# Loading the first group's rows as two halves on two DMA queues

**Trace summary.** One profiled execution on the slowest core, in us unless ns is written; L12 is line 12 of the kernel. 1 busy time (PEld: TensorE's weight loads), 2 busy tenths in 40 slices (PEclk: granted clock), 3 DMA queues, 4 the chain that ended last, 5 costly groups with the idle time before them and its releaser, 6 DMA issues.

```text
span 157.2 us, 3051 instructions; the slowest of 8 cores (152.3 to 157.2 us)
## 1 busy us (share of the span) xinstructions
PE 143.0 (91%) x1060; PEld 127.6 (81%) x1060; DVE 111.9 (71%) x280; ACT 116.0 (74%) x401; POOL 68.6 (44%) x76
## 2 busy tenths in 40 slices
PE   6448987999999799999999999999999999999882
PEld 2137976999998699999999999999998988899441
DVE  1055887568898799989486766898789867445842
ACT  3015536589999999998899989787798996664650
POOL 1021196257461719644253735449753856012400
PEclk9975899699999999999999999999999999999999
DMA  3939980000000000000000000000000000000012
GB/s 46 155 137 180 281 306 14 2 2 4 0 0 0 0 4 0 0 2 0 4 0 0 4 0 2 2 6 0 0 0 0 4 0 0 0 4 0 4 63 67
DMA packets 3150, 5.09 MB, mean 32 GB/s; under 512 B 608, under 2 KB 1760, under 8 KB 3136
## 3 DMA queue, kind: packets, MB, share of 16 engines
q1 hardware_dynamic: 2704, 4.38, 10.4%
q10 hardware_dynamic: 432, 0.53, 1.7%
HBM read 4.38 MB, written 0.52 MB: 31 GB/s over the span
## 4 chain that ended last, share of the span: by engine, by line
PE 69%; DMA 9%; DVE 7%; ACT 6%; issue 5%; POOL 1%; SPq 1%; DVEq 0%; ACTq 0%; POOLq 0%
PE bank L368 16%; PE bank L311 12%; PE bank L312 11%; PE bank L313 11%; PE bank L405 7%; DMA w_qk<-wkT 5%; PE bank L443 5%; ACT probs L684 4%; DMA mask_u<-mask 3%; PE bank L318 2%; DVE kv L859 2%; PE bank L486 1%; PE bank L513 1%; PE bank L499 1%; DVE pt_lo L907 1%
## 5 line engine op out<-in xcount | busy, mean ns | idle before, releaser
L1155 POOL TENSOR_TENSOR probs<-probs,rsum 128x512 f32<-128x512 f32 x32 | 33.2, 1042 | 49.4 <-DVE rsum L902 49.2
L684 ACT ACTIVATE probs<-bank,neg_max 128x128 f32<-128x128 f32 x128 | 45.9, 393 | 3.3 <-DVE neg_max L895 3.3
L368 PE MATMUL bank<-kvT,tT 128*128 128x128 f32 x256 | 33.9, 278 | 0.6 <-DVE tT L881 0.5
L368 PEld LDWEIGHTS bank<-kvT,tT 128*128 128x128 f32 x256 | 31.9, 193 | 2.0 <-issue 0.6
L684 ACT ACTIVATION_READ_ACCUMULATOR probs<-bank,neg_max 128x1 f32 x128 | 29.8, 233 | 0.0
L667 ACT ACTIVATE tT<-bank 128x512 f32<-128x512 f32 x28 | 17.3, 619 | 9.7 <-PE bank L313 9.5
L907 DVE TENSOR_TENSOR pt_lo<-bank,pt_hi 128x512 fp32r<-128x512 f32 x32 | 21.5, 678 | 1.7 <-ACT pt_hi L690 1.6
L895 DVE TENSOR_REDUCE neg_max<-bank 128x4 f32<-128x512 f32 x32 | 22.1, 690 | 0.8
L311 PE MATMUL bank<-latT_hi,a_hi 128*128 128x256 f32 x64 | 20.9, 327 | 0.9 <-DVE latT_lo L865 0.9
L890 DVE TENSOR_TENSOR bank<-bank,mask_add 128x256 f32<-128x256 f32 x32 | 13.6, 425 | 10.4 <-PE bank L368 10.3
L690 ACT ACTIVATE pt_hi<-bank 128x512 fp32r<-128x512 f32 x32 | 20.0, 641 | 0.2 <-PE bank L405 0.2
(11 more groups left out here) (101 smaller groups left out, 280.0 us busy)
## 6 DMA issues: line engine op xcount, KB each, us to landing
w_qk<-wqT ACTq DMA_DIRECT2D x2, 256.0 KB, 7.8
raw<-kv_in SPq DMA_DIRECT2D x2, 256.0 KB, 7.1
w_qk<-wkT SPq DMA_DIRECT2D x2, 256.0 KB, 8.4
w_vo<-wvT SPq DMA_DIRECT2D x1, 512.0 KB, 6.7
w_vo<-wo SPq DMA_DIRECT2D x1, 512.0 KB, 8.6
raw<-kv_in SPq DMA_DIRECT2D x1, 512.0 KB, 9.5
x<-x_in SPq DMA_DIRECT2D x1, 512.0 KB, 9.6
out<-raw SPq DMA_DIRECT2D x3, 128.0 KB, 1.9
```

The lines of the kernel that those rows point to most:

```text
L368: mm = pe.matmul(sc_bank[h][:, n * P:(n + 1) * P], tT[:, g % 2, k, 2 * c:2 * c + 2, :].rearrange("p h q -> p (h q)"), kvT[:, g % 2, k, :], ...
L684: mm = act.activation(probs[:, e, c, :], sc_bank[h][:, n * P:(n + 1) * P], ACT.Exp, bias=neg_max[:, e, c:c + 1], accum_out=sums[:, e, c:c ...
L1155: pool.tensor_tensor(v, v, rsum[:, s % 2, HB * h:HB * (h + 1)].unsqueeze(2).to_broadcast([P, HB, KV]), ALU.mult).then_inc(probs_done, 1)
```

**Starting point.**

| | before |
|---|---|
| time, median of 3 runs | 157.52 us (156.93 to 158.4) |
| profiled execution, its own time | 159.1 us |
| its span on the slowest core (core 2) | 157.2 us (the cores: 152.3 to 157.2) |
| TensorE busy / ScalarE / VectorE / GpSimd | 91% / 74% / 71% / 44% |
| the chain that ended last, by share | PE 69%, DMA 9%, DVE 7%, ACT 6%, issue 5% |
| loads in that chain | key weights 5%, mask 3% |

**Reference program.**

```
xn = layernorm(x)
feat = layernorm(ctx) * gm + bm;  lat = layernorm(xn) * gl + bl
kv = concat(feat, lat)                       # 64 + 64 rows of 128
q, k, v = lat @ Wq * SCALE, kv @ Wk, kv @ Wv # 16 heads of 64
x = x + tanh(g_xattn) * (softmax(q k^T, masked) v) @ Wo
x = x + tanh(g_ffn) * (gelu(layernorm(x) @ U1 @ V1 + b1) @ U2 @ V2 + b2)
```

**Patch.** The load of the first group's rows becomes two loads of 64 partitions (128 KB each). One is the first of the SP queue, the other the first of the ScalarE queue; the weights follow on both. VectorE waits for both loads.

```diff
         def _(sp):
-            sp.dma_start(raw[:, 0:GB, :], kv_in[:, 0:GB, :]).then_inc(raw_in[0], 16)
+            sp.dma_start(raw[0:DH, 0:GB, :], kv_in[0:DH, 0:GB, :]).then_inc(raw_in[0], 16)
             for n in range(2):
                 pairs = slice(NC // 2 * n, NC // 2 * (n + 1))
                 sp.dma_start(w_qk[:, 1, pairs, :], wkT[:, pairs, :]).then_inc(wqk_in[n], 16)
...
+            act.dma_start(raw[DH:P, 0:GB, :], kv_in[DH:P, 0:GB, :]).then_inc(raw_in[0], 16)
             for n in range(2):
                 pairs = slice(NC // 2 * n, NC // 2 * (n + 1))
                 act.dma_start(w_qk[:, 0, pairs, :], wqT[:, pairs, :]).then_inc(wqk_in[n], 16)
...
             def statistics(g):
-                dve.wait_ge(raw_in[RAW_OF[g]], 16)
+                dve.wait_ge(raw_in[RAW_OF[g]], 32 if g == 0 else 16)
```

**Estimate beforehand.** The prediction took a chain of dependent steps at the start, not a busy engine, as the bound. Of 0.7 to 1.3 us gained at the second statistics it passed on 1.0 us: 157.5 - 1.0 = 156.5 us, range 155.0 to 157.8 us.

**After the run.** The edit saved 1.1% of the run time.

| | before | after |
|---|---|---|
| time, median of 20 runs each | 158.05 us (156.93 to 158.92) | 156.53 us (155.21 to 158.41) |
| ratio to before | | 0.989 (95% interval 0.9861 to 0.992) |
| profiled execution, its own time | 159.1 us | 157.61 us |
| its span on the slowest core | 157.2 us (core 2) | 155.8 us (core 7) |

By the ratio the kernel gained 158.05 x 0.011 = 1.74 us (1.26 to 2.20 us). The ratio compares the fast executions alone, which leaves out four of the changed kernel (157.61 to 158.41 us, the profiled one among them) and none of before; over all 20 of each the medians differ by 1.52 us. In the profiled execution after, cores 5 and 7 took 155.8 us each and the other six 150.7 to 153.6 us.

The account below looks back on a forecast made before the run.

Parts of the forecast that it names:

- The rows land 1.4 to 1.9 us earlier: First group's row load at the start: both halves together land 5.5 to 6 us after issue, where the first rows took 7.4 us.
- nothing competes with the two halves any more: Start of both DMA queues: the 256 KB of rows no longer shares the engines with the query weights heading the other queue.
- The first weights gain too, so the transposes move by 1.5 us: TensorE's start: less is ahead of the first weights, so the transposes at 12.35 us move forward by about 1.5 us.
- VectorE's readiness for the second statistics: Before the second group's statistics: VectorE would be ready at 16.9 us but could start them only at about 17.6 us.
- Evener queues: Weight loads on both queues: they may end, and so the second group's rows be issued, up to 0.6 us earlier.
- The second group's rows then bind: Second group's statistics: rows landing near 17.47 us allow a start at 17.6 instead of 18.33 us; 0.7 to 1.3 us gained.
- As much as is kept there, 1.0 us, reaches the end: Behind the second statistics: everything is dependent work, so 1.0 us passes to the end, 157.5 to 156.5 us.
- The way to the other side: ScalarE's queue: its weights land over 1 us later, the second rows follow, 158.2 us; slower by over 1% had chance 0.07.

**Why the prediction was right, and where it was off.**

The prediction was 156.5 us, from a gain of 1.0 us; measured were 156.53 us and a ratio of 0.989 (0.9861 to 0.992). The direction, the place and the mechanism were right: rows that land earlier bring the chain of dependent steps at the start forward, and the second group's rows then hold part of it back. That the time was met to 0.03 us is luck. The three runs that the prediction started from had a median of 157.52 us and the 20 runs of before 158.05 us, and the gain was larger than forecast by about as much: 1.74 us (1.26 to 2.20 us) by the ratio, 1.52 us by the medians of all 20. The chances put 0.61 on a change within 1% and 0.32 on more; by the ratio the kernel is 1.1% faster, with 1% inside the interval.

The main cause is that the first rows no longer share the DMA engines with weights that start at the same moment on the other queue. On the mean of eight cores VectorE uses them 1.50 us earlier (7.08 to 5.58 us) and TensorE's transposes start 1.08 us earlier (11.17 to 10.09 us). With all loads of the changed kernel kept, and only the use of the rows held back until the first weights were there (8.21 us on the mean), the kernel took 159.32 us, 2% above the changed kernel, so the earlier use is what pays. The order does it, not the split: with the two halves behind one another on one queue the kernel became slower (158.92 us, ratio 1.0063), and with one undivided load and the weights issued 0.6 to 1.0 us later it took 156.57 us (ratio 0.9919), as good as the change within the intervals.

Point by point:

- The rows land 1.4 to 1.9 us earlier: right, 1.50 us on the mean. The mean hides the spread: before, the latest core used them at 8.83 us, after at 6.47 us. That nothing competes with the two halves any more went too far: with one undivided load and all weights held until 1.74 us the rows were used at 4.51 us on the mean, 1.07 us earlier still, which points to the weights that follow on both queues.
- The first weights gain too, so the transposes move by 1.5 us: the size was off. The weights moved by 0.27 us (TensorE's folds of them start at 8.37 and 8.10 us on the mean), and after the change they hold the transposes on six of eight cores, so these moved by 1.08 us. VectorE's readiness for the second statistics still came forward by 1.47 us on the mean (17.22 to 15.75 us), as forecast (18.33 to 16.9 us). Evener queues did not end the weights up to 0.6 us earlier either; all weights were there 0.15 us later (9.47 and 9.62 us).
- The second group's rows then bind, so only 0.7 us is kept at their statistics, or up to 1.3 us if the weights end earlier: right in kind. No core waited for them before; after, five of eight did, up to 2.39 us, and the statistics moved by 0.54 us on the mean. The landing was taken as fixed at 6.8 us after issue, and on the slowest core it took 8.3 us.
- As much as is kept there, 1.0 us, reaches the end: too small against the times, and which step behind the statistics makes up the difference is not shown. In the profiled pair the means keep 0.54 us at the statistics, 0.69 us at the first exponential of the softmax and 0.91 us at the end of the spans, close to the forecast; the times gained 1.52 to 1.74 us. Of that 0.17 us lies outside the slowest core's span, a part that the forecast did not have: 1.97 us before and 1.80 us after on the mean of the executions compared. Why is not shown.

  One thing that moves in between looks like a gain and is hardly one. The first masking of the scores comes 1.23 us earlier on the mean (22.31 to 21.09 us). Before, VectorE's second standardisation often ran beside GpSimd's scaling of the first rows; after, on some cores, it ran ahead of it. Core 2 before, then core 7 after:

```profile
21.00 1.28 POOL L1162 TENSOR_TENSOR kv<-kv,row 128x512 f32<-128x512 f32 x1
21.07 3.12 DVE L859 TENSOR_SCALAR kv<-raw,kv_mv,kv_r 128x128 f32<-128x128 f32 x4 [0.55 <-POOL kv_r L1190]
```

```profile
21.07 1.11 DVE L860 TENSOR_SCALAR kv<-raw,kv_mv,kv_r 128x128 f32<-128x128 f32 x4 [0.55 <-POOL kv_r L1191]
22.17 1.28 POOL L1163 TENSOR_TENSOR kv<-kv,row 128x512 f32<-128x512 f32 x1 [1.13 <-DMA row<-rows]
```

  The same four operations start at the same moment and take 3.12 us beside GpSimd's work and 1.11 us ahead of it; GpSimd started later there because it waited 1.13 us for a load of its own. But the first exponential comes at 26.31 us on that core before and at 26.61 us on the other after. From the start of this standardisation to the first exponential the cores need 4.64 us before and 4.49 us after on the mean, so by then 0.15 us of this is left.
- The way to the other side, ScalarE's weights landing over 1 us later: it did not happen; all weights were there 0.15 us later on the mean.

What stays open is the price of the wait for the second group's rows. With these rows issued right behind the weights the wait was gone on every core, but the weights landed later, and the kernel took 156.87 us (ratio 0.9952, interval 0.9897 to 1.0008), no better than the change.

TensorE's clock, which the prediction left out, was not separated either, and it is a candidate for the part of the gain that the forecast lacked. Over the first 20 us it is granted 0.84 of full speed on the mean of the cores before and 0.92 after, and it is lowest in the two kernels that took longest: 0.83 with the rows used late (159.32 us) and 0.80 with the halves on one queue (158.92 us). It does not order them all: with ScalarE's weights alone held it is 0.94, and the time 157.21 us. Over whole spans it is 0.980 before and 0.986 after on the mean of the executions compared. It fell around waits: before, all cores are at 0.50 between 10 and 12 us, where TensorE waits for weights and rows, and core 7 after was granted 0.68 between 22 and 26 us, where TensorE had just stood idle for 2.36 us for VectorE's copy. So earlier rows may pay in two ways, by the steps that start sooner and by a clock that holds; no run held the clock fixed, and their shares stay open.

**What to carry to other kernels.**

At the start of a kernel like this one the load that the longest chain hangs on should be ahead of every other load on all queues: with weights starting beside them on the other queue the rows were used at 7.08 us on the mean, with all weights held until 1.74 us at 4.51 us. A split over queues is one way to that order, and a short hold of the rest is another. Where the time is that of the slowest of eight cores, read a load's landing on every core before sizing it: the mean can move as far with two orders and the slowest core not. When a chain moves forward, look at the next transfer it meets, and follow a gain past the step where it shows first: here 1.23 us at the masking were 0.69 us at the exponential. And look at the granted clock where a wait gets shorter.

**What the runs showed of the hardware.**

- Neighbouring cores need not get their first data alike. With one load of rows and ScalarE's weights held until 1.5 us, one core of each pair used its rows at 4.2 to 4.7 us and the other at 6.7 to 7.7 us, and between 3 and 4.5 us of their own traces the cores of one pair had 184 and 60 GB/s.
- The same 256 KB load landed 6.8 us after issue on the slowest core before and 8.3 us on the slowest core after, at nearly the same moment (10.67 and 10.01 us).
- VectorE's standardisation of four tiles took 1.11 us alone, 3.12 us on a core where it ran beside an operation of GpSimd of 1.28 us and what followed it there, and up to 3.16 us (with the rows used late).
- A low TensorE clock late in the start goes with about 1.5 us on a core. With the rows used late, cores 0 to 3 were granted 0.50 to 0.86 in the stretches of 2 us between 26 and 30 us and needed 130.7 to 131.0 us from the first exponential to the end; cores 4 to 7 were granted 1.00 there and needed 129.2 to 129.3 us.
- The time outside the slowest core's span was 1.80 to 1.81 us in all three kernels that load the first rows as halves on two queues, and 1.95 to 1.98 us in all that load them on one queue, whole or as halves (means of the executions compared).
